# Value products in pairs of heads, bias rows picked by an identity column, and a loop written out

### Which function is being tuned?

```python
x = x + tanh(g_xattn[0]) * performer(layernorm(x), ctx, ctx, random_features)      # 16 heads, causal, linear
x = x + tanh(g_ffn[0])   * (attention(layernorm(x), 16 heads) + top2_of_8_linear_experts)
x = x + tanh(g_xattn[1]) * topk_attention(layernorm(x), ctx, 8 heads of 64, topk=64)
x = x + tanh(g_ffn[1])   * (top2_of_8_silu_experts + shared_silu)
x = x + tanh(g_xattn[2]) * attention(layernorm(x), ctx, 16 heads of 8)
x = x + tanh(g_ffn[2])   * (shared_gelu + top2_of_8_gelu_experts)
x = x + tanh(g_xattn[3]) * topk_attention(layernorm(x), ctx, 16 heads of 8, topk=32)
x = x + tanh(g_ffn[3])   * attention_with_projections_mixed_over_16_experts
```

### What does the change do?

Performer and HeadAttention compute value products at every second head, for two heads in turn, as PlainHeads does; HeadAttention gets four buffers for the transposed weights in place of two, and its masked queries (q1) two in place of four. A bias row is no longer multiplied with a row of ones: the stationary operand is column r of the identity, spread over 128 columns, and the moving one the whole 128-row block in which the bias is row r. The router's, the gate's and the mixture's small operands (9, 1 and 48 rows) are filled with zeros to 128 rows. The loop over pairs of batches is a Python loop, so its four blocks are in the program three times. The six order strings are others, with the same number of letters in each lane. In the diff the strings and repeated edits are cut.

```diff
@@ -37,9 +37,10 @@
 PACK4W = [("qp", E16 * D), ("kp", E16 * D), ("vp", E16 * D), ("op", E16 * D)]
-ROWS = [("bgate0", E8), ("br2", E8), ("gates", E16), ("g", 8)]
-
-BELOW = {"bias0": ["bv0", "bout1", "bv2"], "bias2": ["bo2", "bv3", "bo3"]}
+ROWS = [("gates", E16), ("g", 8)]
+
+BELOW = {"bias0": ["bv0", "bout1", "bv2", "bgate0"], "bias2": ["bo2", "bv3", "bo3", "br2"]}
+BIAS_ROW = {name: E8 + 1 + i for names in BELOW.values() for i, name in enumerate(names)}
 FIRST = [("const", CONST), ("pack1", PACK1)]
...
@@ -103,10 +104,10 @@
         return self.bufs[name]
-    def one(self, name):
-
-        r = max((32 * (names.index(name) + 1) for names in BELOW.values() if name in names), default=0)
-        return self.w["ones"][r:r + 1, :]
+    def pick(self, name):
+
+        r = BIAS_ROW[name]
+        return self.w["ident"][:, r:r + 1].broadcast_to([P, P])
     def turn(self, out, tile):
@@ -330,17 +331,19 @@
         u = self.at(s, 3, 0)
-        if u >= 0:
-            g, a = divmod(u, HG)
+        if u >= 0 and u % 2 == 1:
+            g, a = divmod(u - 1, HG)
             pe.wait_ge(self.a_masked, u + 1)
-            if u == 0:
+            if u == 1:
                 pe.wait_ge(self.v_ready, 1)
                 pe.wait_ge(self.oT_copied, g)
-            out = b[2][PAD * a:PAD * (a + 1), (g % 2) * T:(g % 2 + 1) * T]
-            nc.tensor.matmul(out, self.v[:, 0, u, :], self.a[u % 4][:, 0:T], start=True, stop=False)
-            nc.tensor.matmul(out[:, P:T], self.v[:, 1, u, :], self.a[u % 4][:, T:T + P], start=False,
-                             stop=True).then_inc(self.pv_done, 1)
+            for kt in range(NT):
+                for i in range(2):
+                    mm = nc.tensor.matmul(b[2][PAD * (a + i):PAD * (a + i + 1), (g % 2) * T + kt * P:(g % 2 + 1) * T],
+                                          self.v[:, kt, u - 1 + i, :], self.a[(u - 1 + i) % 4][:, kt * T:T + kt * P],
+                                          start=(kt == 0), stop=(kt == NT - 1))
+            mm.then_inc(self.pv_done, 1)
         if self.close(s) == 0:
@@ -364,12 +367,12 @@
             if u >= 4:
-                act.wait_ge(self.pv_done, u - 3)
+                act.wait_ge(self.pv_done, u // 2 - 1)
             nc.scalar.activation(self.a[u % 4], b[u % 2][:, 0:3 * P], ACT.Copy).then_inc(self.a_copied, 1)
             g = u // HG
-            act.wait_ge(self.pv_done, u + 1)
+            act.wait_ge(self.pv_done, 2 * g + 2)
             nc.scalar.activation(self.oT[:, g, :], b[2][:, (g % 2) * T:(g % 2 + 1) * T], ACT.Copy).then_inc(self.oT_copied, 1)
@@ -432,7 +435,7 @@
 class HeadAttention(TopSelect):
-    RING = 4
+    RING = 2
     def __init__(self, k, side, layer, x, ctxT, banks, tag, topk, gate):
@@ -441,8 +444,9 @@
         buf = Workspace(k, side)
-        self.kT, self.qT, self.q1 = buf.kT[:, 0, :], buf.kT[:, 1, :], buf.qT
-        self.v, self.p, self.pT, self.oT = buf.v, buf.p, buf.pT, buf.oT
+        self.kT, self.qT, self.q1 = buf.kT[:, 0, :], buf.kT[:, 1, :], buf.qT[:, 2:4, :]
+        self.v, self.p, self.oT = buf.v, buf.p, buf.oT
+        self.pT = [buf.pT[:, u, :, :] for u in range(2)] + [buf.kT[:, 2:4, :], buf.qT[:, 0:2, :]]
         self.nmax = k.sb(f"att_nmax{side}", [P, H, NT])
@@ -484,7 +488,7 @@
                 nc.tensor.matmul(out, self.kvT[:, j * P:(j + 1) * P], w[f"wv{L}"], start=True, stop=False)
-                mm = nc.tensor.matmul(out, self.k.one(f"bv{L}"), w[f"bv{L}"], start=False, stop=True)
+                mm = nc.tensor.matmul(out, self.k.pick(f"bv{L}"), w[f"bv{L}"], start=False, stop=True)
         mm.then_inc(self.proj, 1)
@@ -505,15 +509,8 @@
         u = self.at(s, 2, 0)
-        if u >= 0:
-            g, a = divmod(u, HG)
-            pe.wait_ge(self.pT_copied, u + 1)
-            if a == 0 and g > 0:
-                pe.wait_ge(self.oT_copied, g)
-            for kt in range(NT):
-                mm = nc.tensor.matmul(b[3][PAD * a:PAD * (a + 1), (g % 2) * T:(g % 2 + 1) * T], self.v[:, kt, u, :],
-                                      self.pT[:, u % 2, kt, :], start=(kt == 0), stop=(kt == NT - 1))
-            mm.then_inc(self.pv_done, 1)
+        if u >= 0 and u % 2 == 1:
+            self.pe_pv(pe, u - 1)
         c = self.close(s)
@@ -527,8 +524,29 @@
                 nc.tensor.matmul(out, self.otT[:, j * P:(j + 1) * P], w[f"wo{L}"], start=True, stop=False)
-                mm = nc.tensor.matmul(out, self.k.one(f"bo{L}"), w[f"bo{L}"], start=False, stop=True)
+                mm = nc.tensor.matmul(out, self.k.pick(f"bo{L}"), w[f"bo{L}"], start=False, stop=True)
             mm.then_inc(self.out_ps, 1)
+
+    def copy_pT(self, act, u):
+
+        act.wait_ge(self.pT_ps, u + 1)
+        if u >= 4:
+            act.wait_ge(self.pv_done, u // 2 - 1)
+        self.k.nc.scalar.activation(self.pT[u % 4], self.banks[2][:, :].rearrange("p (k t) -> p k t", k=NT),
+                                    ACT.Copy).then_inc(self.pT_copied, 1)
+
+    def pe_pv(self, pe, u):
+
+        g, a = divmod(u, HG)
+        pe.wait_ge(self.pT_copied, u + 2)
+        if a == 0 and g > 0:
+            pe.wait_ge(self.oT_copied, g)
+        for kt in range(NT):
+            for i in range(2):
+                mm = self.k.nc.tensor.matmul(self.banks[3][PAD * (a + i):PAD * (a + i + 1), (g % 2) * T:(g % 2 + 1) * T],
+                                             self.v[:, kt, u + i, :], self.pT[(u + i) % 4][:, kt, :],
+                                             start=(kt == 0), stop=(kt == NT - 1))
+        mm.then_inc(self.pv_done, 1)
     def pe_back(self, pe):
@@ -601,8 +619,8 @@
             self.keep_top(pool, u)
-        u = self.at(s, 0, 0) + 3
-        if 3 <= u < H:
+        u = self.at(s, 0, 0) + 2
+        if 2 <= u < H:
             self.pool_q1(pool, u)
...
@@ -1024,7 +1042,7 @@
         self.m8 = k.sb(f"rt_m8{side}", [P, NT, 8])
-        self.comb, self.combT = k.sb(f"rt_comb{side}", [P, NT, E8 + 1]), k.sb(f"rt_combT{side}", [E8 + 1, T])
+        self.comb, self.combT = k.sb(f"rt_comb{side}", [P, NT, P]), k.sb(f"rt_combT{side}", [P, T])
         n = f"rt{side}{tag}_"
@@ -1037,13 +1055,13 @@
             if self.bias is not None:
-                mm = nc.tensor.matmul(out, w["ones"][0:1, :], w[self.bias], start=False, stop=True)
+                mm = nc.tensor.matmul(out, self.k.pick(self.bias), w[self.bias], start=False, stop=True)
         mm.then_inc(self.logits, 1)
         for j in range(NT):
-            tr = self.k.turn(self.t_bank[0:E8 + 1, j * P:(j + 1) * P], self.comb[:, j, :])
+            tr = self.k.turn(self.t_bank[:, j * P:(j + 1) * P], self.comb[:, j, :])
         tr.then_inc(self.turned, 1)
...
@@ -1436,8 +1454,8 @@
         self.sum = k.sb("mix_sum", [P, NT])
-        self.parts, self.left = k.sb("mix_parts", [P, NT, PARTS * E16], BF16), k.sb("mix_left", [P, NT, E16])
-        self.wT, self.wb, self.zT = k.sb("mix_wT", [PARTS * E16, T], BF16), k.sb("mix_wb", [P, E16, T]), k.sb("mix_z", [P, E16, T])
+        self.parts, self.left = k.sb("mix_parts", [P, NT, P], BF16), k.sb("mix_left", [P, NT, E16])
+        self.wT, self.wb, self.zT = k.sb("mix_wT", [P, T], BF16), k.sb("mix_wb", [P, E16, T]), k.sb("mix_z", [P, E16, T])
         rest = k.sb("mix_rest", [P, 8, T])
...
@@ -1485,7 +1503,7 @@
                 mm = nc.tensor.matmul(b[:, (e % 2) * T:(e % 2 + 1) * T],
-                                      self.k.part_rows16[0:PARTS * E16, e:e + 1].broadcast_to([PARTS * E16, P]), self.wT[:, :],
+                                      self.k.part_rows16[:, e:e + 1].broadcast_to([P, P]), self.wT[:, :],
                                       start=True, stop=True)
...
@@ -1938,8 +1958,7 @@
         run_block(k, [Chunk1(k, 0, roomy), Chunk0(k, 1, 1)], ORDER_FIRST)
-        with nc.Fori(0, NB // 2 - 1) as n:
-            i = n * 2
+        for i in range(0, NB - 2, 2):
             run_block(k, [Chunk1(k, 1, roomy), Chunk2(k, 0, True)], ORDER_1_2)
...
```

### What did one profiled run look like?

The page is one execution under the profiler, slowest core; times in us unless marked ns, Lnnn a source line. Parts: engine busy times, 40 slices in busy tenths (PEclk is TensorE's granted clock), DMA queues, the critical chain, the costliest instruction groups (busy, mean ns, idle before and its releaser), DMA issues. The chain is left out here.

```text
span 2614.6 us, 41494 instructions
## 1 busy us (share of the span) xinstructions
PE 2272.2 (87%) x12585; PEld 1702.6 (65%) x12585; DVE 2050.4 (78%) x8036; ACT 1383.6 (53%) x3333; POOL 908.9 (35%) x1398
## 2 busy tenths in 40 slices
PE   5888888899989789898989888889998988989776
PEld 3565676576758657666767667657675866757455
DVE  1398996958889796977879899695888989696881
ACT  2435565664645356674544556566464545667431
POOL 4141213336352222426435221333635222242422
PEclk9889898999999988999999989899999998999787
DMA  2000100010000200001000100001000010000100
GB/s 102 7 1 19 55 1 1 1 71 1 3 7 1 77 1 1 1 1 71 1 9 1 48 30 1 1 1 71 1 3 7 1 75 1 1 1 1 65 3 3
DMA packets 9933, 48.88 MB, mean 19 GB/s; under 512 B 738, under 2 KB 7906, under 8 KB 8162
## 3 DMA queue, kind: packets, MB, share of 16 engines
q1 hardware_dynamic: 9698, 46.07, 4.6%
HBM read 45.02 MB, written 1.05 MB: 18 GB/s over the span
## 5 line engine op out<-in xcount | busy, mean ns | idle before, releaser
L184 DVE MATCH_REPLACE8 workQ<-top_eight,workQ 128x256 f32<-128x256 f32 x1664 | 667.6, 409 | 0.0
L186 DVE MAX8 top_eight<-workQ 128x8 f32<-128x256 f32 x1664 | 618.4, 413 | 0.3
L220 POOL TENSOR_TENSOR att_pQ<-att_pQ,top_rest 128x512 f32<-128x512 f32 x192 | 245.4, 1278 | 223.7 <-ACT top_rest L213 223.4
L669 PE MATMUL bank<-workP 128*128 128x256 f32 x1024 | 285.8, 404 | 29.4 <-ACT att_pP L799 23.0
L799 ACT ACTIVATE att_pP<-bank,att_nmaxP 128x256 f32<-128x256 f32 x512 | 215.8, 478 | 92.8 <-DVE att_nmaxP L848 92.1
L669 PEld LDWEIGHTS bank<-workP 128*128 128x128 f32 x1024 | 183.8, 197 | 96.0 <-issue 62.4
L821 POOL TENSOR_SCALAR workP<-workP,const 128x256 f32<-128x256 f32 x256 | 125.5, 494 | 278.1 <-PE bank L669 204.9
L236 ACT ACTIVATE att_pTQ<-bank 128x512 f32<-128x512 f32 x192 | 115.4, 601 | 180.3 <-PE bank L113 179.7
L848 DVE TENSOR_REDUCE att_nmaxP<-bank 128x2 f32<-128x512 f32 x256 | 173.0, 682 | 32.5 <-PE bank L669 31.5
L192 POOL TENSOR_SCALAR att_nmaxQ<-top_lead 128x2 f32<-128x2 f32 x192 | 37.0, 192 | 455.5 <-DVE top_lead L186 455.4
L186 DVE MAX8 top_lead<-bank 128x8 f32<-128x256 f32 x384 | 145.1, 419 | 59.3 <-PE bank L469 50.4
(11 more groups left out here) (300 smaller groups left out, 4779.1 us busy)
## 6 DMA issues: line engine op xcount, KB each, us to landing
expert_w<-in_pack3w SPq DMA_DIRECT2D x4, 4608.0 KB, 14.4
expert_w<-in_pack4w SPq DMA_DIRECT2D x4, 4096.0 KB, 13.7
pack<-in_pack SPq DMA_DIRECT2D x1, 2266.0 KB, 11.7
pack<-in_pack SPq DMA_DIRECT2D x1, 1028.0 KB, 7.2
mix_wb<-in_ctx SPq DMA_DIRECT2D x1, 1024.0 KB, 4.8
x_in<-in_x SPq DMA_DIRECT2D x8, 128.0 KB, 2.2
ctx_tok<-in_ctx SPq DMA_DIRECT2D x8, 128.0 KB, 2.2
ctxT<-in_ctxT SPq DMA_DIRECT2D x8, 128.0 KB, 2.5
```

What stands on the lines that cost most here:

```text
L184: ins = nc.vector.match_replace(self.work[:, u % 2, j, :], eight, src, GONE)
L186: ins = nc.vector.max(eight, src)
L220: self.k.nc.gpsimd.tensor_tensor(v, v, self.rest[:, :, :], ALU.subtract).then_inc(self.p_ready, 1)
L669: mm = self.k.nc.tensor.matmul(self.banks[u % 2][:, j * T:(j + 1) * T], self.q1[:, u % self.RING, j * P:(j + 1) * P], self.kT, start=True, ...
```

### How long did it take before?

| what | before |
|---|---|
| time, median of three runs | 2612.79 us (2609.82 to 2616.78) |
| profiled execution: time, span | 2616.44 us, 2614.6 us |
| TensorE matmul busy | 2272.2 us (87%) |
| TensorE weight load busy | 1702.6 us (65%) |
| VectorE busy | 2050.4 us (78%) |
| ScalarE busy | 1383.6 us (53%) |
| GpSimd busy | 908.9 us (35%) |
| granted TensorE clock | 0.93 of full |

### What was predicted before the run?

TensorE was taken to bound the blocks where most of the change acts, VectorE close behind; half of 125 us of TensorE, taken as 65 us, plus 8 us for the loop made 73 us, giving 2540 us, range 2490 to 2590.

### What happened to the run time?

Run time went down by 3.4%.

The changed kernel takes 2523.11 us (median of 4 runs, 2522.3 to 2525.55) against 2614.14 us for the kernel before in the same comparison: a ratio of 0.9655, 95% interval 0.9638 to 0.9672, or 91 us less. The profiled execution has a span of 2521.1 us and a mean granted TensorE clock of 0.936.

The account below looks back on a forecast made before the run.

Parts of the forecast that it names:

- TensorE bounds the blocks and time taken from it shows: Where top-32 attention, first layer and mixture run together, TensorE is busy 150.61 of 156.80 us, VectorE 128.64.
- Pairs take 85 us from TensorE, and half reaches the end: Pairing value products of top-32 attention (63 us) and Performer (47 us): 85 of 110 us of TensorE counted, half reaching the end.
- All operands at full height save 40 us of TensorE, 20 at the end: Some 80 bias, router and gate places at 0.5 us each: 40 us of TensorE, half of it reaching the end.
- The written-out loop saves 8 us: At the batch-pair loop's two jumps back, straight code saves about 5 us, with the other engines perhaps 8.
- The strongest way to the other side: Top-32 rounds on VectorE wait about 0.8 us more a head, 128 times, 100 us, ending about 2640 us; slower 0.05.

### Why was the prediction right on the total and wrong in its parts?

The measured 91 us have two causes of the same size. One is that the small products (bias rows, router and gate) no longer leave the 128-row shape of TensorE: with the written-out loop and this alone the kernel took 2558.96 us for 2617.36, 58 us less. The other is value products in pairs together with orders fitted to them: with the written-out loop and these two alone it took 2563.59 us, 54 us less. Each brings 18 us less when the other is there (40 and 36 us), which is how 58 and 54 become 94, and the loop written out took 4 us of it. Pairs and orders can't be valued one by one: with full height, pairs in the orders of before brought 8 us, the new orders with single products cost 40 us, and both brought 36.

**TensorE bounds the blocks and time taken from it shows.** Right in the sum, not for each part. TensorE's busy time fell by 155 us (125 forecast) and the time by 91 (73 forecast), 59% for the half assumed. But full height brought 58 us of time for 80 us of TensorE, and the pairs in the orders of before 8 us for 68.

**Pairs take 85 us from TensorE, and half reaches the end.** The mechanism was right: two heads in different column groups of 32 take the 0.77 us that one Performer head took. Against single products in the new orders the pairs take 101.6 us of TensorE away, in the orders of before 68.0 (2197.6 to 2129.6 us busy). In the orders of before only 8 us of that reached the end. Idle time that the profile puts to waits of TensorE rose from 350 to 409 us, while VectorE's fell by 6 only (474 to 468): what TensorE no longer did, it waited. In the profiled execution span times the clock that was lacking rose too, from 143 us (2557.8 x 0.056) to 161 us (2550.2 x 0.063), but another run had a clock of 0.943 and took 2550.10 us all the same, so this part isn't firm. With the orders fitted to the pairs, the block of chunks 3+0+4 went from 155.9 to 148.0 us, and pairs and orders together brought 54 us without full height, 36 with it, around the 42 that half of 85 is. On tiles, the Trainium skill, "TensorEngine Tiling (Array Packing)", section Tiling Modes, says that different tiles can load weights and multiply in parallel; the traces agree, and also where the program writes the second head behind the first (2521.87 us for 2523.11).

**All operands at full height save 40 us of TensorE, 20 at the end.** This is the term that was mis-sized. It took 80 us of TensorE (2278.0 to 2197.6) and 58 us of time in the orders of before, 65 and 40 us in the new ones. The trace of the kernel before has 128 products from one row and 32 from nine (256 and 64 records), so the forecast allowed 0.25 us for each of 160. With the 7.5 us of the mixture's operands taken off, and the router's 24 transposes counted in with the products, the runs give 0.36 us each in the new orders (57.4 us) and 0.46 us in the orders of before (72.9 us). At full clock a bias product of 2 x 128 columns runs 0.41 us to the next product, for 0.22 us when the shape stays; at half clock it is 0.72 us for 0.43; and the product of full height between two of them pays as much again. I had these at full clock only. And more than half reached the end, 62 to 73%. Some 35 of the 160 products of the kernel before ran at half clock, by their time to the next product. They stand at the starts of stages, and with low operands the clock stayed at half longer there: at the start of a block of chunks 3+2 for 13.5 us against 6.8 us. Span times lacking clock was 190 us with low operands (2561.9 x 0.074) and 161 us with full ones (2521.1 x 0.064), 29 of the 41 us between the two spans; in the orders of before it was 185 against 143 us, 42 of 51. That much of the gain came by way of the clock is read from these sums and stretches and not shown; no run held the clock fixed, and the busy time of TensorE counts the time at half clock too. It isn't the number of working rows: with operands of 64 rows the kernel took 2571.1 us, no better than the 2563.59 us with 1, 9 and 48 rows. And it isn't the count of places: the mixture's operands at 48 rows cost 3.3 us, though they are 128 products. In the blocks 3+0+4 and 1+0+4, where the clock is 0.98, they cost next to nothing; nearly all of it fell in the block 3+4, where the clock was 0.81. The Trainium skill, "TensorEngine Tiling (Array Packing)", section Tiling Modes, has it that a change of tiling mode drains TensorE; by that rule each crossing costs whatever the height, and the trace agrees, with some 0.2 us at full and 0.3 us at half clock for each product on either side of a change.

**The written-out loop saves 8 us.** Wrong. The 6.2 us idle behind each jump did vanish, but with the loop alone written out the kernel took 2617.36 us for 2613.11, 1.002 times as long. I counted an idle time of one engine at a block's start as time of the whole. In the profiled execution the two blocks behind a jump were 7.0 us shorter and four other blocks 6.6 us longer; why these grew is not shown. No run has the jumps in the changed kernel, so what the loop is worth there is open.

**The strongest way to the other side (new orders and a ring of two make the selection wait, 2640 us).** It didn't come: VectorE's waits for score products of the top-32 attention fell from 50.4 to 28.7 us, and TensorE's waits for masked queries went from 9.9 to 10.9 us only.

The total came out inside the range because the terms' errors went opposite ways: the loop and, in the orders of before, the pairs brought less, full height brought more, and the orders, for which no term stood, brought 28 us on top of the pairs. That the total came within 17 us of the 2540 forecast is in part luck.

### What carries over to other kernels?

In a stream of 128-row products, don't use an operand of few rows because it is small: a bias row multiplied through a column of the identity against a full 128-row block streams the same columns, and such products, with the router's, were worth 40 to 58 us here. Products of 32 columns to different column groups are free in pairs, in any order within the pair, but an engine that has become faster needs the order of the steps fitted anew, or the gain ends as waiting. Where small products stand at the start of a block and the profile has the clock at its half level there, read their cost from rows at that level. And take two changes out one at a time and both together: here each alone was worth 54 to 58 us, and both 94.

### What did the runs show of the hardware that was not expected?

- Products of 32 columns overlap across column groups even when two products of one group stand before those of the other: 0.78 us for a pair head after head, 0.77 us in turn.
- A 64-row operand is no better than a 1-row one among 128-row products: 2571.1 us against 2563.59 us, and 2523.11 us at 128 rows.
- Full height moved the mean granted clock of the profiled executions from 0.929 to 0.944 in the orders of before, the reverse from 0.936 to 0.926 in the new ones.
- Without the loop's jumps the kernel was not faster (ratio 1.002, 1.0009 to 1.003), although TensorE's idle time at the entries of the blocks 1+2 fell from 33.1 to 25.0 us.
